# A reordered front and 18 unread matmuls in a layer-norm, attention and FFN kernel

**Profile.** The page is one execution under the profiler, slowest core; times in us unless marked ns, Lnnn a source line. Parts: engine busy times, 40 slices in busy tenths (PEclk is TensorE's granted clock), DMA queues, the critical chain, the costliest instruction groups (busy, mean ns, idle before and its releaser), DMA issues.

```text
span 1268.3 us, 17351 instructions; the slowest of 8 cores (1264.0 to 1268.3 us)
## 1 busy us (share of the span) xinstructions
PE 1227.3 (97%) x5662; PEld 556.0 (44%) x5700; DVE 819.0 (65%) x1310; ACT 642.7 (51%) x591; POOL 90.7 (7%) x113
## 2 busy tenths in 40 slices
PE   2979999999999999999999999999999999999998
PEld 0434444444444444444444444444444444444443
DVE  7387777776446777776545676676445677566454
ACT  2467454454655445355565444544656535545561
POOL 7000000000110000000111000000111000000111
PEclk9979999999999999999999999999999999999999
DMA  9911343334778233332777211111777111111665
GB/s 286 339 37 51 83 87 97 84 74 93 124 128 156 75 84 83 100 83 56 142 123 145 67 34 50 42 43 51 118 132 134 49 50 41 43 50 34 134 115 101
DMA packets 33767, 121.16 MB, mean 96 GB/s; under 512 B 3936, under 2 KB 4144, under 8 KB 33680
## 3 DMA queue, kind: packets, MB, share of 16 engines
q0 software_dynamic: 11472, 41.24, 21.1%
q1 hardware_dynamic: 21760, 78.65, 21.0%
q10 hardware_dynamic: 448, 0.15, 0.1%
HBM read 69.97 MB, written 50.33 MB: 95 GB/s over the span
## 4 chain that ended last, share of the span: by engine, by line
PE 96%; DVE 1%; DMA 1%; issue 1%; ACT 0%; ACTq 0%; DVEq 0%
PE bank L682 13%; PE bank L688 13%; PE bank L658 13%; PE bank L631 13%; PE bank L653 13%; PE bank L646 13%; PE bank L662 13%; PE bank L590 2%; DMA dv_sb<-dv_d 1%; PE bank L508 1%; PE bank L502 1%; PE bank L580 1%; PE bank L582 1%; PE bank L489 1%; PE bank L674 1%
## 5 line engine op out<-in xcount | busy, mean ns | idle before, releaser
L761 ACT ACTIVATE w<-raw,n 128x2048 f16<-128x2048 uint8 x188 | 366.0, 1998 | 0.0
L785 ACT COPY ts<-bank 128x512 f32<-128x512 f32 x94 | 55.1, 586 | 260.5 <-PE bank L631 260.5
L1107 DVE TENSOR_TENSOR ts<-bank,ts 128x512 f32<-128x512 f32 x93 | 64.3, 692 | 161.8 <-PE bank L646 161.8
L682 PE MATMUL bank<-xt,w 128*128 128x512 f16 x496 | 117.2, 379 | 0.0
L631 PE MATMUL bank<-xh,w 128*128 128x512 f16 x496 | 117.2, 379 | 0.0
L658 PE MATMUL bank<-xt,w 128*128 128x512 f16 x496 | 117.2, 379 | 0.0
L646 PE MATMUL bank<-xt,w 128*128 128x512 f16 x496 | 117.2, 379 | 0.0
L662 PE MATMUL bank<-xh,w 128*128 128x512 f16 x496 | 117.2, 379 | 0.0
L688 PE MATMUL bank<-xh,w 128*128 128x512 f16 x496 | 117.2, 379 | 0.0
L653 PE MATMUL bank<-xh,w 128*128 128x512 f16 x496 | 117.2, 379 | 0.0
L1114 DVE TENSOR_TENSOR ts<-bank,ts 128x512 f32<-128x512 f32 x93 | 64.3, 692 | 39.2 <-PE bank L653 39.0
(11 more groups left out here) (196 smaller groups left out, 1638.5 us busy)
## 6 DMA issues: line engine op xcount, KB each, us to landing
raw<-w_d SPq DMA_DIRECT2D x96, 512.0 KB, 4.1
out_d<-ts POOLq DMA_DIRECT2D x62, 512.0 KB, 7.8
x_sb<-u_in SPq DMA_DIRECT2D x8, 1024.0 KB, 22.1
out_d<-x_sb SPq DMA_DIRECT2D x16, 512.0 KB, 16.9
xs<-u_in SPq DMA_DIRECT2D x16, 512.0 KB, 5.2
out_d<-xs POOLq DMA_DIRECT2D x16, 512.0 KB, 5.6
sg_sb<-out_d SPq DMA_DIRECT2D x2, 512.0 KB, 9.3
out_d<-sg_sb SPq DMA_DIRECT2D x4, 256.0 KB, 3.4
```

What stands on the lines that cost most here:

```text
L682: mm = t.matmul(BD, wk(n, A22, k), mv(T4, k), start=False, stop=(k == NP - 1), skip_group_check=True)
L761: s.activation(w_sb[(n + 2) % NW][:, b * WB:(b + 2) * WB], raw_sb[(n + 2) % NR][:, b * WB:(b + 2) * WB], AF.Identity, bias=n128[:, :]).the ...
L785: s.copy(ts(n, P1), BA).then_inc(p1_cp, 1)
L1107: v.tensor_add(ts(n, U2), BB, ts(n, P1)).then_inc(u2_done, 1)
```

**Old kernel.**

| quantity | value |
|---|---|
| median time | 1269.83 us |
| profiled execution, own time | 1269.84 us |
| profiled execution, span of the slowest core | 1268.3 us |
| spans of the 8 cores | 1264.0 to 1268.3 us |
| TensorE busy | 1227.3 us (97% of the span) |
| VectorE busy | 819.0 us (65%) |
| ScalarE busy | 642.7 us (51%) |
| GpSimd busy | 90.7 us (7%) |
| TensorE's share of the chain that ended last | 96% |

**Reference program.**

```python
x = u                                              # (1, 8192, 2048) f32
n = layernorm(x)                                   # eps 1e-5
s = n @ W_b_rank @ W_b_state                       # 2048 -> 64 -> 256
s = butterfly(s, A_factors)                        # 8 levels of 2x2 factors
x = x + s @ W_c_rank @ W_c_model + D_vec * n       # 256 -> 64 -> 2048
n = layernorm(x)
g = n @ ((gate_w - 128) * gate_scale).T            # 2048 -> 8192
v = n @ ((up_w - 128) * up_scale).T
x = x + (silu(g) * v) @ ((down_w - 128) * down_scale).T
```

**Change tried.** Several pieces of the front change place, engine or shape, and matmuls without a reader are added:

- The DMA of `dv_sb` is issued first on ScalarE's queue, with a semaphore of its own; `wcm_f` is loaded after the first pair of x tiles and not before it. The loads of `t3w` move behind the butterfly on GpSimd.
- The sum, centring and scaling of `wcm_f` is interleaved with the casts of the first six tiles, and TensorE's two groups of mean matmuls move into the tile loop (after tiles 1 and 5). Pass b runs seven tiles behind (`LAG`), and the small matmul groups move to later tiles. The two matmuls with `g_sb` come ahead of the last five steps of pass b.
- `rowa` and `rowc` become one tile of 35 rows, so that 8 transposing matmuls replace 16.
- The first unit's weight conversion (`convert0(0, b)`) moves from ScalarE to GpSimd, as do the memsets of `t3c` and `wt_sb`; the two `zx` copies move into ScalarE's loop over the tiles.
- The product of the two scales is spread from a third group of `rcol` columns, in a spread of its own (`sa_mm`); `wt_sb` is half as wide. `coef(0)` is issued ahead of the wait for the second scale.
- `idle_work(n)` issues n matmuls of 128x512 into `PA`: 6 ahead of the wait for the second scale, 12 after the last spread.

```diff
+LAG = 7
-    rowa = sbe("rowa", [3, T], F32)
-    rowc = sbe("rowc", [3, T], F32)
+    rows = sbe("rows", [35, T], F32)
...
         # SyncE
             y.dma_start(wbr_f[:, :], wbr_d[:, :]).then_inc(wbr_in, 16)
-            y.dma_start(wcm_f[:, :], wcmt_d[:, :]).then_inc(wcm_in, 16)
             for q in range(NX):
                 y.dma_start(x_v[:, per * q:per * (q + 1), :], ...)
+                if q == 0:
+                    y.dma_start(wcm_f[:, :], wcmt_d[:, :]).then_inc(wcm_in, 16)
...
         # GpSimd
-            g.dma_start(t3w[0:64, :], wcm_d[:, :]).then_inc(t3w_in, 16)
-            g.dma_start(t3w[64:65, :], dvr_d[:, :]).then_inc(t3w_in, 16)
+            g.memset(t3c[64:128, :], 0.0).then_inc(zero_set, 1)
+            g.wait_ge(zero_set, 1)
+            g.memset(t3c[96:97, :], 1.0).then_inc(zero_set, 1)
+            g.memset(rows[:, :], 0.0).then_inc(zero_set, 1)
...
             for lvl in range(8):
                 butterfly(lvl)
+            g.dma_start(t3w[0:64, :], wcm_d[:, :]).then_inc(t3w_in, 16)
+            g.dma_start(t3w[64:65, :], dvr_d[:, :]).then_inc(t3w_in, 16)
+            g.wait_ge(qt_mm, 1)
+            g.memset(wt_sb[:, :], 0.0).then_inc(wt_zero, 1)
+            g.wait_ge(raw_in[0], 16)
+            for b in range(4):
+                g.tensor_scalar_add(wblk(-2, b), raw_sb[0][:, b * WB:(b + 1) * WB],
+                                    -128.0).then_inc(conv0[0], 1)
...
         # TensorE
-            (wcm_mm, dsum_mm and wdv_mm matmuls ahead of the tile loop)
+            def wcm_mean(): ...
+            def wdv_mean(): ...
             for k in range(KC):
                 (pass a of tile k, pass c of tile k)
-                if k == 4:
+                if k == 1:
+                    wcm_mean()
+                if k == 5:
+                    wdv_mean()
+                if k == 7:
                     t3c_tiles(0)
-                if k == 6:
+                if k == 9:
                     t3c_tiles(1)
-                if k == 8:
+                if k == 11:
                     gram()
-                if k == 10:
+                if k == 12:
                     state_t()
-                if k == 12:
+                if k == 14:
                     state_g()
-                if k >= 6:
-                    pass_b(k - 6)
-            for k in range(KC - 6, KC):
+                if k >= LAG:
+                    pass_b(k - LAG)
+            for k in range(KC - LAG, KC - 5):
                 pass_b(k)
             (two matmuls with g_sb)
+            for k in range(KC - 5, KC):
+                pass_b(k)
...
             for i in range(8):
-                t.matmul(PA[:, i * 6:i * 6 + 3], rowa[:, i * 128:(i + 1) * 128],
-                         ident[0:3, 0:3], start=True, stop=True)
-                mm = t.matmul(PA[:, i * 6 + 3:i * 6 + 6], rowc[:, i * 128:(i + 1) * 128],
-                              ident[0:3, 0:3], start=True, stop=True)
+                mm = t.matmul(PA[:, i * 35:(i + 1) * 35], rows[:, i * 128:(i + 1) * 128],
+                              ident[0:35, 0:35], start=True, stop=True)
...
+            def idle_work(n):
+                for i in range(n):
+                    t.matmul(PA[:, 0:H], identb[:, :], xlnk(i, 0, H), start=True, stop=True)
             t.wait_ge(rc_done, 1)
             spread(PQ, lambda i: rcol[:, i:i + 1].to_broadcast([128, 128]), r1_mm)
+            idle_work(6)
             t.wait_ge(rc_done, 2)
             spread(PX, lambda i: rcol[:, 8 + i:9 + i].to_broadcast([128, 128]), r2_mm)
+            t.wait_ge(wt_done, 1)
+            spread(PS[0:64, :], lambda i: rcol[:, 16 + i:17 + i].to_broadcast([128, 64]), sa_mm)
             t.wait_ge(wt_done, 3)
-            spread(PS, lambda i: wt_sb[:, i * 128:(i + 1) * 128], sx_mm)
+            spread(PS[64:128, :], lambda i: wt_sb[:, i * 64:(i + 1) * 64], sx_mm)
+            idle_work(12)
...
         # ScalarE
+            s.dma_start(dv_sb[:, :], dv_d[:, :]).then_inc(dv_in, 16)
             s.dma_start(af_sb[:, :], ...)
             s.dma_start(q0_sb[:, :], ...)
             s.dma_start(wcr_sb[:, :], ...)
-            s.dma_start(dv_sb[:, :], dv_d[:, :]).then_inc(att_in, 16)
...
-            convert0(0, 0) ... convert0(0, 3), zx copies   (between the rstd steps)
             for k in range(KC):
                 s.wait_ge(y_mm, k + 1)
                 s.copy(xhk(k), Y[k % 2][:, :]).then_inc(xln_done, 1)
+                (zx copies at k == 1 and k == 4)
...
         # VectorE
             cast(0)
+            cast(1)
+            v.wait_ge(wcm_in, 16)
+            stack_sum(wcm_f, wcm_sum)
+            cast(2)
+            v.wait_ge(wcm_mm, 1)
+            centre(wcm_v, wcm_v, H, wcm_cent)
+            cast(3)
+            v.wait_ge(wcm_cent, 1)
+            v.tensor_copy(wb_v[:, :, 64:128], wcm_v).then_inc(wq1_done, 1)
             v.wait_ge(wq1_done, 1)
             v.tensor_mul(wcm_v, wcm_v, dv_sb ...).then_inc(wdv_done, 1)
-            cast(1)
+            cast(4)
             stack_sum(wcm_f, wdv_sum)
-            cast(2)
+            cast(5)
             centre(wb_v[:, :, 0:64], wcm_v, H + 64, wdv_cent)
-            for k in range(3, KC):
+            for k in range(6, KC):
                 cast(k)
...
+            coef(0)
             v.wait_ge(r_done, 2)
             v.tensor_copy(rcol[:, 8:16], r2).then_inc(rc_done, 1)
+            v.tensor_mul(rcol[:, 16:24], r1, r2).then_inc(wt_done, 1)
-            v.tensor_mul(wt_v[:, :, 0:64], r1 ..., r2 ...).then_inc(wt_done, 1)
-            coef(0)
             for hh in range(2):
-                v.wait_ge(sx_mm, hh + 1)
+                v.wait_ge(sa_mm, hh + 1)
                 v.tensor_mul(t3x[0:64, lo:hi], PS[0:64, lo:hi], g2_sb[0:64, lo:hi])
```

More of the change, by code:

```diff
@@ L87, in build_nc @@
     early = ExitStack()
-    with nc.sbuf_tensor("wt_sb", [128, 8 * 128], BF16) as wt_sb:
+    with nc.sbuf_tensor("wt_sb", [128, 8 * 64], BF16) as wt_sb:
         pass
@@ L120, in build_nc @@
     ndm = sb("ndm", [128, 2], F32)
-    st6 = sb("st6", [128, 8 * 6], F32)
+    st6 = sb("st6", [128, 8 * 35], F32)
     sm = sb("sm", [128, 12 * 8], F32)
-    rcol = sb("rcol", [128, 2 * 8], BF16)
+    rcol = sb("rcol", [128, 3 * 8], BF16)
     t3x = sb("t3x", [128, T], BF16)
@@ L144, in build_nc @@
     att_in = sem("att_in")
+    dv_in = sem("dv_in")
     t3w_in = sem("t3w_in")
@@ L152, in build_nc @@
     zero_set = sem("zero_set")
+    wt_zero = sem("wt_zero")
     bfly = sem("bfly")
@@ L202, in build_nc @@
     r2_cp = sem("r2_cp")
+    sa_mm = sem("sa_mm")
     sx_mm = sem("sx_mm")
@@ L216, in build_nc @@
     xt_done = sem("xt_done")
-    conv0 = sem("conv0")
+    conv0 = [sem("conv0_0"), sem("conv0_1")]
     conv = sem("conv")
@@ L346, in _ @@
                 if u < NR + 2:
-                    y.wait_ge(conv0, 4 * (u - NR + 1))
+                    y.wait_ge(conv0[u - NR], 4)
                 else:
@@ L379, in _ @@
             g.wait_ge(ones_set, 1)
+            g.wait_ge(zero_set, 3)
             g.affine_select(ident[:, :], onesf[:, :], pattern=[[1, 128]], base=0,
@@ L382, in _ @@
                             fill=0.0).then_inc(ident_set, 1)
-            g.wait_ge(zero_set, 1)
             g.dma_start(t3c[64:65, :], dvr_d[:, :]).then_inc(t3c_in, 16)
@@ L439, in _, with wcm_mean, wdv_mean @@
             t.matmul(PS[:, 0:64], onesf[:, :], wsum[:, :], start=True, stop=True).then_inc(wbr_mm, 1)
[L440 to L447, removed]
+            def wcm_mean():
+                t.wait_ge(wcm_sum, 1)
+                t.matmul(PS[:, H:H + 64], onesf[:, :], wsum[:, :],
+                         start=True, stop=True).then_inc(wcm_mm, 1)
+            def wdv_mean():
+                t.wait_ge(dsum_done, 2)
+                t.matmul(PS[:, 64:66], onesf[:, :], dsum[:, :],
+                         start=True, stop=True).then_inc(dsum_mm, 1)
+                t.wait_ge(wdv_sum, 1)
+                t.matmul(PS[:, H + 64:H + 128], onesf[:, :], wsum[:, :],
+                         start=True, stop=True).then_inc(wdv_mm, 1)
             def t3c_tiles(half_of):
@@ L478, in state_g @@
             def state_g():
-                t.wait_ge(att_in, 32)
+                t.wait_ge(att_in, 16)
                 t.wait_ge(qt_cp, 1)
@@ L499, in _ @@
                     t.wait_ge(dvc_done, 4)
+                if k == LAG:
+                    t.wait_ge(wdv_cent, 1)
                 for hh in range(2):
@@ L601, in _ @@
                     if k == 1:
-                        t.wait_ge(conv0, 4)
+                        t.wait_ge(conv0[0], 4)
                         t.wait_ge(r1_cp, 2)
                     std(k - 1, 0)
-            t.wait_ge(conv0, 8)
+            t.wait_ge(conv0[1], 4)
             for k in range(KC):
@@ L704, in _, with convert0 @@
                              AF.Square).then_inc(x_sq, 1)
-                if k in (6, 8):
-                    i = (k - 6) // 2
+                if k in (9, 11):
+                    i = (k - 9) // 2
                     s.wait_ge(t3c_mm, i + 1)
```

(49 more changed lines are left out.)

**Outcome.** About level: a run takes 0.46% less time than it did.

| quantity | before | after |
|---|---|---|
| median time | 1269.58 us | 1263.83 us |
| ratio | 1 | 0.9954, 95% interval 0.9941 to 0.9967 |
| span of the slowest core | 1268.3 us | 1261.5 us |
| TensorE busy | 1227.3 us | 1231.8 us |
| GpSimd busy | 90.7 us | 107.1 us |

The account below looks back on a forecast made before the run. TensorE was taken to bound the kernel, so only the front could give time: 6 + 0.7 + 2.7 + 3 - 0.7 = 11.7 us, so 1258 us, range 1251 to 1264 us.

Parts of the forecast that it names:

- the unread matmuls: Around the scale waits: they fill much of the 3.89 us wait, ymm starts at full clock, saving about 3 us.
- the largest term: Tile loop at the front: it would end near 47 us instead of 53.1, 6 us won.
- What bounds the kernel: Whole kernel: TensorE, 96% of the chain, busy throughout behind the first 105 us; only the front can give time.
- The early start: Front: pass a starts some 13 us in, not 27.1; tile 6 cast near 27 us; loop ends 6 us earlier.
- The low clock in the loop: Tile loop from tile 6: 2.5 us more at the low clock, on top of about 17 us of TensorE.
- the slower side: Unread matmuls at 0.43 us, last twelve ending 2 us behind first scaled tile, low clock eating the lead: 1273 us.
- Eight transposes for sixteen: Behind the tile loop: transposes that started at 58.1 us and ended at 63.3 us; halving them saves about 2.7 us.
- the earlier g matmuls: End of the tile loop: moved earlier, they hide a copy behind pass b, 0.7 us won.
- the hold-up of the second spread: At the second scale: the first six unread matmuls may delay the second spread by 0.7 us.

**Why the prediction was right in its direction and twice too large.**

The main cause of the measured 5.75 us is the reordered and reshaped front, not the unread matmuls: with the 18 matmuls taken out the kernel still took 1264.6 and 1265.2 us against 1269.27 us before, and added alone to the kernel before they changed nothing (ratio 0.9999, interval 0.9989 to 1.0009). By the mean of the cores, 2.4 us come from the earlier end of the tile loop, 3.35 us from the shorter way from there to the copied sums, and 1.25 us from the higher clock at the scaled tiles, less 0.5 us in the two stages between; that is 6.5 us against 6.6 us by the mean span of the cores. Which of the reordered pieces make up the 2.4 us no run separates. The measured 1263.83 us lies only 0.2 us inside the slow end of the stated range (1251 to 1264 us), while the largest term was missed by 3.6 us: that the range held is partly luck.

- **What bounds the kernel** was right: only the front moved. The stages of the front account for the whole difference of the spans.
- **The early start, forecast to end the loop over the 16 tiles 6 us earlier, gave 2.4 us. This is the step that failed.** Pass a, the first matmuls on the cast tiles, did start near 13 us as forecast (12.3 us). But the prediction let tile 6 be cast near 27 us, counting VectorE's weight work and no wait in it. In the trace of core 7 it is cast at 32.4 us, 7.6 us after its data (30.8 us by the mean of the cores). VectorE's instructions run in their program's order, and ahead of that cast stands the centring of the second weights, which waits 2.73 us for a mean that TensorE makes behind tile 5 (2.1 us on core 0, 2.73 us on all others). The run that moved only this wait and the two operations behind it (the negated mean and the centring) behind the cast of tile 7 took 1260.06 us, ended the loop at 47.2 us by the mean of the cores (45.4 to 49.0 us), where the prediction had said 47, and left all later stages as they were. So the 3.4 us by which the loop ended later than that were this one place in VectorE's order. The Trainium skill, in "TensorE: Matmul & The Clock Gate", the section "Architectural detail: the array is 16× 32×32, not 1× 128×128", calls VectorE's queue a strict FIFO; the 2.73 us for which data lay ready and VectorE stood still agree with that.
- **The low clock in the loop** was in the forecast as 2.5 us on top of 17 us of TensorE's work, and as part of the slower side. The size was about right: with the wait moved, TensorE took 17.4 us from tile 6 to the loop's end on core 0, at the full clock, and 19.5 us on core 7, where the clock was low up to about 35 us. In the changed kernel TensorE, started early and fed in pieces, ran at a granted clock of 0.68 from 20 to 30 us and 0.50 from 30 to 37 us on core 7, where the kernel before had 1.00 from 33 us on (core 0). That the low clock by itself cost a certain part of the 3.4 us was not tried apart from the order that caused it.
- **Eight transposes for sixteen (forecast 2.7 us) and the earlier g matmuls, which hide a copy behind pass b (forecast 0.7 us), gave 3.35 us together**, but not in those shares. With 16 transposes put back, the kernel took 1265.43 us, which is 1.6 us more than with 8, and the stage from the loop's end to the copied sums took 8.9 us and not 6.8. In the kernel before the clock fell in the middle of the transposes on six of the eight cores, at about 60 us on core 0 (0.22 us a transpose until then, 0.43 us from then on); on the two others the stage took 8.75 us, and with 16 transposes put back 8.5 us where the clock stayed up. By these cores the halved count is worth about 1.75 us, the earlier g matmuls 0.25 us, and the clock, which the prediction did not have here, 1.35 us of the mean. That the sum fits so well is luck. What the prediction did not count either: the wider copy of the sums takes 0.45 us and not 0.21 us.
- **The unread matmuls, forecast at 3 us less 0.7, gave 1 to 1.5 us** (1264.6 and 1265.2 us without them, 1263.83 us with them). The mechanism was right: without them the matmuls that form the first scaled tile (the first ymm) run at 0.43 us each and the stage of the 16 scaled tiles lasts 29.0 us, with them 0.22 us and 27.0 us. The size was not. The prediction read 6 us at the low clock off core 0 of the kernel before and halved them; over its eight cores the low clock lasted 3.1 to 6.5 us behind the first ymm, 4.4 us by the mean, and half of that is 2.2 us. And at the full clock TensorE has to wait: from the first ymm to the second group of FFN matmuls it took 6.5 us without the unread matmuls (core 3, 68.1 to 74.6 us) and 4.4 us with them (core 7, 69.9 to 74.3 us), where sixteen matmuls at 0.22 us are 3.5 us; 0.36 us of the difference is the wait for the second scaled tile. So the scaled tiles gave 2.0 us against the changed kernel without the unread matmuls and 1.25 us against the kernel before, and the hold-up of the second spread behind the first six cost 0.3 us by the mean and not 0.7.
- **The slower side** (twelve matmuls at the low clock that end behind the first scaled tile) did not come: on core 7 the twelve took 2.76 us and ended 1.22 us ahead of it. In the kernel before with the 18 matmuls added, where the wait behind the twelve was 1.70 us on core 4, the clock fell again at the second ymm, and on four cores with 1.49 to 1.63 us it did not; the gain is that fragile. The Trainium skill says in "TensorE: Matmul & The Clock Gate", section "Part 1: The HAM clock gate", that the throttled state is the default and that activity releases it. Here that agrees with the rise after the first six matmuls and with the fall after the wait. The fall in the middle of the 16 transposes, which ran without a gap, is not what it would lead one to expect.

**What to carry to other kernels.**

When work is started earlier, follow each engine's order instruction by instruction up to the next wait that crosses engines: an early start of 14.8 us was worth 2.4 us, and moving one wait, which stood ahead of casts whose data lay ready, by two tiles gave about 3.5 us more. Read a term from all cores before sizing it: the low clock that lasted 6 us on core 0 lasted 4.4 us by the mean. Unread matmuls that keep TensorE's clock up paid here only where the real work followed them closely; measure them with and without, since alone they gave nothing. A count of small matmuls can be costlier than its sum at full clock, since the clock may fall while they run, as it did here on six of eight cores.

**What the hardware showed that was not expected.**

- TensorE's clock fell while TensorE was busy: in the kernel before it went to the lower level at about 60 us on core 0, in the middle of 16 transposes of three columns that followed each other without a gap (0.22 us each until then, 0.43 us from then on).
- It also fell with short gaps only: behind 1.70 us and 0.36 us of waiting for the first two scaled tiles, in the kernel before with the 18 matmuls added (four cores of eight; on the others, with 1.49 to 1.63 us, it stayed up).
- GpSimd took 2.76 to 3.21 us for each 128x1024 conversion of weights (11.42 us for four), for which ScalarE took 1.13 to 1.15 us in the kernel before. No engine waited for it: the four ended at 59.1 us, 13 us ahead of the first FFN matmuls at 72.4 us. On core 7 of the changed kernel:

```profile
47.65 11.42 POOL L421 TENSOR_SCALAR w<-raw 128x1024 f16<-128x1024 uint8 x4
```

- Ahead of the first recorded change of the clock the windows can't be trusted: core 0 of the kernel before shows 1.00 from 27 to 33 us, where its chain has two matmuls of pass a in 0.85 us and more, which is the length at the lower level.

```profile
27.00:33.00 6.00, 6.00 (x15) 0.72 (x13) 6.00 (x9) 2.27 (x3) 4.26 (x5) 1.00 1.02 337
```

```profile
27.14 0.85 PE bank L502 x2
```
